# A fused graph-attention and expert kernel: one register load moved, one of four one-hot chunks made by GpSimd

**Profiler page.** One profiled execution on the slowest core, in us unless ns is written; L12 is line 12 of the kernel. 1 busy time (PEld: TensorE's weight loads), 2 busy tenths in 40 slices (PEclk: granted clock), 3 DMA queues, 4 the chain that ended last, 5 costly groups with the idle time before them and its releaser, 6 DMA issues.

```text
span 1467.8 us, 24338 instructions
## 1 busy us (share of the span) xinstructions
PE 1279.5 (87%) x7040; PEld 1131.3 (77%) x7041; DVE 899.7 (61%) x1802; ACT 506.3 (34%) x1009; POOL 565.0 (38%) x474
## 2 busy tenths in 40 slices
PE   5887787889998798989999992997899999999993
PEld 2544345469998587679999992897899999999993
DVE  5887898988885895658764561343354444444444
ACT  5978871157773276331111110111111111111110
POOL 4000000000000000760037765888987870663872
PEclk9989998999999899999999996898899999999996
DMA  5577400101100010884359866676666662653899
GB/s 203 197 289 296 165 1 6 52 22 37 39 0 1 0 38 17 267 279 153 108 190 410 319 197 232 206 225 213 206 228 210 214 209 95 191 193 126 196 243 325
DMA packets 102550, 242.18 MB, mean 165 GB/s; under 512 B 11665, under 2 KB 45339, under 8 KB 101852
## 3 DMA queue, kind: packets, MB, share of 16 engines
q1 hardware_dynamic: 67388, 136.47, 27.9%
q10 hardware_dynamic: 26784, 73.36, 14.1%
q0 software_dynamic: 8320, 31.63, 7.6%
HBM read 155.22 MB, written 86.19 MB: 164 GB/s over the span
## 4 chain that ended last, share of the span: by engine, by line
PE 35%; POOL 9%; DMA 7%; issue 5%; DVE 1%; POOLq 1%; SPq 0%; DVEq 0%; ACT 0%; ACTq 0%
PE banks L1630 19%; PE banks L1649 9%; POOL w_lo L1500 6%; DMA raw<-in_gWu 4%; POOL w_hi L1484 2%; PE banks L1617 2%; PE banks L1584 2%; DMA raw<-in_gWd 1%; PE banks L1638 1%; PE banks L1602 1%; DMA base_dram<-y 1%; DMA w_hi<-y_dram,place_i 0%; DMA y_dram<-y 0%; SPq L1378 0%; PE banks L1593 0%
## 5 line engine op out<-in xcount | busy, mean ns | idle before, releaser
L1500 POOL TENSOR_TENSOR w_lo<-raw,w_hi 128x768 fp32r<-128x768 f32 x162 | 301.8, 1863 | 181.0 <-PE banks L1630 90.1
L1630 PE MATMUL banks<-w_hi,x_hi 128*128 (+1 forms) x828 | 298.9, 361 | 51.4 <-POOL w_lo L1500 46.9
L1754 ACT CAST x_hi<-banks 128x384 fp32r<-128x384 f32 x140 | 67.3, 481 | 661.2 <-issue 200.7
L1630 PE MATMUL banks<-w_lo,x_hi 128*128 (+1 forms) x828 | 286.1, 346 | 0.0
L1630 PE MATMUL banks<-w_hi,x_lo 128*128 (+1 forms) x828 | 285.4, 345 | 0.0
L1630 PEld LDWEIGHTS banks<-w_hi,x_hi 128*128 128x128 f32 x828 | 161.2, 195 | 53.7 <-issue 52.0
L904 PEld LDWEIGHTS banks_a<-h,weights 128*128 128x128 f32 x1200 | 181.0, 194 | 20.8 <-DVE weights L1051 16.0
L904 PE MATMUL banks_a<-h,weights 128*128 128x194 f32 (+1 forms) x1200 | 183.9, 314 | 14.4 <-DVE weights L1051 13.7
L1630 PEld LDWEIGHTS banks<-w_lo,x_hi 128*128 128x128 f32 x828 | 161.5, 195 | 0.0
L1630 PEld LDWEIGHTS banks<-w_hi,x_lo 128*128 128x128 f32 x828 | 161.1, 195 | 0.1
L1484 POOL TENSOR_SCALAR w_hi<-raw 128x768 fp32r<-128x768 f32 x162 | 145.2, 896 | 3.1 <-DMA raw<-in_sWu 3.1
(11 more groups left out here) (261 smaller groups left out, 2115.4 us busy)
## 6 DMA issues: line engine op xcount, KB each, us to landing
list_dram<-h SPq DMA_DIRECT2D x5, 4656.0 KB, 14.0
x_row<-list_dram ACTq DMA_DIRECT2D x52, 388.0 KB, 3.8
raw<-in_gWg SPq DMA_DIRECT2D x96, 192.0 KB, 2.7
raw<-in_gWu SPq DMA_DIRECT2D x96, 192.0 KB, 3.5
raw<-in_gWd SPq DMA_DIRECT2D x48, 384.0 KB, 3.3
y_dram<-y ACTq DMA_DIRECT2D x48, 384.0 KB, 3.6
y_dram<-h SPq DMA_DIRECT2D x5, 1536.0 KB, 17.3
x_row<-xh_dram ACTq DMA_DIRECT2D x20, 384.0 KB, 3.8
```

The lines of the kernel that those rows point to most:

```text
L1500: nc.gpsimd.tensor_tensor(w_lo[:, b, q * D:(q + 1) * D], r, hi.bitcast(F32), ALU.subtract).then_inc(piece_cut, 1)
L1630: last = nc.tensor.matmul(ps[:, 0:I], rows[b][:, k, :], piece(buffer, w, k, which * I, I), start=(k == 0 and m == 0), stop=(k == KD - 1 an ...
L1754: nc.scalar.copy(x_hi[b][:, 3 * part:3 * part + 3, :], ps_x[:, 0:I]).then_inc(x_hi_ready, 1)
```

**Old kernel.**

| What | Before |
|---|---|
| Median of 3 runs | 1467.38 us (1461.14 to 1471.14) |
| The profiled execution: its time, its span | 1469.56 us, 1467.8 us |
| Mean granted clock of TensorE | 0.947 of full speed |
| Busy in 50 to 100 us: PE, DVE, ACT, POOL | 40.40, 40.60, 41.74, 0.00 us |
| Busy in 100 to 150 us: PE, DVE, ACT, POOL | 41.43, 42.24, 41.42, 0.00 us |
| First and last add to the counts (L459) | start at 22.3 and 218.7 us |
| Median of one: key one-hot L453, source `Abs` L288, add L459 | 316, 388, 570 ns |

**Task.**

```python
def gat_conv(x, src, dst, W, a_src, a_dst, bias, H, C, n):
    h = (x @ W).reshape(n, H, C)
    s_src = (h * a_src).sum(-1)
    s_dst = (h * a_dst).sum(-1)
    e = jax.nn.leaky_relu(s_src[src] + s_dst[dst], NEG_SLOPE)
    ee = jnp.exp(e - jax.ops.segment_max(e, dst, num_segments=n)[dst])
    alpha = ee / jax.ops.segment_sum(ee, dst, num_segments=n)[dst]
    out = jax.ops.segment_sum(alpha[:, :, None] * h[src], dst, num_segments=n)
    return out.reshape(n, H * C) + bias

out1 = gat_conv(x_norm, src, dst, W1, a_src1, a_dst1, b1, 4, 192, 1250)
out2 = gat_conv(out1, src, dst, W2, a_src2, a_dst2, b2, 2, 96, 1250)
```

**Patch.** VectorE's load of the place register moves from just ahead of the add to just behind the keys, ahead of the other work of the slot. ScalarE makes three of a group's four source chunks, in two steps as before. GpSimd makes the fourth in one `tensor_scalar` with `is_equal`; TensorE and the end of the stage wait for it as well. The first three groups' chunks come ahead of the spreading of the vectors, the next three are interleaved with the last three scalings of `W1`, and each one from the fifth group on waits until TensorE has used the buffer. The general path at the end, which these inputs don't take, still makes all four on ScalarE.

```diff
 # GpSimd
+                def last_chunk(g):
+                    nc.gpsimd.tensor_scalar(hot_src[g % RING][:, CHUNK - 1, :], column_ids[:, 0:P],
+                                            src_r[:, g * CHUNK + CHUNK - 1:(g + 1) * CHUNK], None, ALU.is_equal)\
+                        .then_inc(last_sources, 1)
+
                 pool.wait_ge(consts_made, 5)
+                pool.wait_ge(range_found, 1)
+                for g in range(SOURCES):
+                    last_chunk(g)
                 pool.wait_ge(vectors_out, 1)
...
-                for k in range(KD):
+                def scale_w1(k):
                     pool.wait_ge(b_done, k + 1)
                     nc.gpsimd.tensor_scalar(w1[:, k, :], w1[:, k, :], vector_cols[:, k:k + 1], 1.0, ALU.mult, ALU.mult)\
                         .then_inc(w1_scaled, 1)
+
+                for k in range(KD // 2):
+                    scale_w1(k)
+                for g in range(SOURCES, GROUPS):
+                    if g >= RING:
+                        pool.wait_ge(pairs_ready, g - RING + 1)
+                    last_chunk(g)
+                    if g < SOURCES + KD // 2:
+                        scale_w1(KD // 2 + g - SOURCES)
 # ScalarE
-                def sources(hot_s, g, signal, count):
-
-                    for c in range(CHUNK):
+                def sources(hot_s, g, signal, count, chunks=CHUNK - 1):
+
+                    for c in range(chunks):
...
-                    every = hot_s[:, :, :].rearrange("p c n -> p (c n)")
+                    every = hot_s[:, 0:chunks, :].rearrange("p c n -> p (c n)")
 # TensorE, for each group
                         pe.wait_ge(sources_ready, g + 1)
+                        pe.wait_ge(last_sources, g + 1)
 # VectorE, for each group
                             key_columns(hot_key[(g + 2) % RING], g + 2).then_inc(keys_ready, 1)
+                        base = dve.value_load(base_i[0:1, ds(g, 1)], min_val=0, max_val=NP - WIN)
                         if t == 0 and slot == 1:
...
                             project_out(t)
-                        base = dve.value_load(base_i[0:1, ds(g, 1)], min_val=0, max_val=NP - WIN)
                         dve.wait_ge(pairs_ready, g + 1)
```

More of the change, by code:

```diff
@@ L184, in edges_and_projection @@
         x0_ready = sem("x0_ready")
+        last_sources = sem("last_sources")
         b_spread = sem("b_spread")
@@ L324, in _ @@
                             act.wait_ge(gen_added, w * GROUPS + g + 2)
-                            sources(hot_src[0], g, gen_src, w * GROUPS + g + (GROUPS + 1))
+                            sources(hot_src[0], g, gen_src, w * GROUPS + g + (GROUPS + 1), CHUNK)
             @block.tensor
@@ L545, in _ @@
                 dve.wait_ge(sources_ready, GROUPS)
+                dve.wait_ge(last_sources, GROUPS)
                 wide = dve.value_load(base_i[0:1, LISTED:LISTED + 1], min_val=0, max_val=LISTED)
```

**After the run.** Run time went down by 1.1%.

| | Before | After |
|---|---|---|
| Median, runs of the comparison | 1468.28 us (1461.14 to 1471.14, 4) | 1451.55 us (1450.0 to 1452.41, 4) |
| Span of the profiled execution | 1467.8 us | 1449.5 us |
| First, third, last add to the counts start at | 22.26, 36.30, 218.74 us | 22.86, 36.18, 199.85 us |
| From the last add to the end of the span | 1249.1 us | 1249.6 us |
| VectorE busy of 100 us (60 to 160 us) | 80.86 us | 96.34 us |

The kernel became faster: ratio 0.9886, 95% interval 0.9856 to 0.9916. All of it comes from the loop of the 80 groups. From the third add on, when the loop has settled, it took 218.74 - 36.30 = 182.44 us before and 199.85 - 36.18 = 163.67 us after, 18.77 us less; the rest of the kernel kept its length within 0.5 us and passed the gain on.

A forecast was written before the change was run, and what follows sets the result against it. The prediction took VectorE to lead the first stage's loop of adds, with TensorE waiting for its keys. From 1467.4 us it took 12 us for the register load and added 4 us for GpSimd: 1459 us, range 1446 to 1473 us.

The forecast's parts named there:

- The direction and the mechanism: First-stage loop: VectorE leads, TensorE waits for its keys (29.5 us), and the register load delays the add; 1459 us from 1467.4.
- ScalarE's relief: First-stage loop: taking a source chunk from ScalarE, which waits 26.7 us for TensorE, was counted at nothing.
- the gain of the load: VectorE before the adds: loading the place register right behind the keys was to gain 12 us of 15.0 us idle.
- the choice of rows: VectorE's idle time before the adds: 10.8 us put down to issue and 4.2 us to the dots were counted.
- TensorE's pace taking some back: First-stage loop: TensorE's own pace, with the remaining wait for the dots, was to cut 15.0 us to 12 us gained.
- The wait for the dots themselves: VectorE between dots and add: this part of the 15.0 us idle was to stay after the load moved.
- The cost of GpSimd: Beside VectorE's keys and dots: of 77 GpSimd operations every second holds VectorE up some 0.1 us net, about 4 us.
- The rival that had every one stop VectorE for most of its length: First-stage loop: 80 GpSimd operations cost up to 32 us, kernel up to 1487 us; slower by over 1% had chance 0.12.
- The price of one GpSimd operation: GpSimd in the first-stage loop: operations of this width were taken at a median of 398 ns.
- its three outcomes: Whole kernel: faster by over 1% had chance 0.30, within 1% 0.58, slower by over 1% 0.12.

**Why the prediction was right in direction and short in size.**

The main cause of the outcome is the place of the register load in VectorE's part of the loop, the 80 groups of edges in the first stage. With the load alone moved, and nothing else of the change, the kernel took 1448.17 us against 1466.46 us, 0.9877 of before; with everything else of the change and the load in its old place it took 1468.81 us, 1.0019 of before.

**The direction and the mechanism were right.** The prediction said that VectorE leads the loop, that TensorE waits for its keys and not for ScalarE's sources, and that the load's latency stands between the end of other work and the add. VectorE's idle spells in front of the adds were 26.66 us before and 2.04 us with the load alone moved. The profile doesn't show the load itself, but the spells stand where its place in the code says. In the kernel before, of the adds that come straight behind the keys, with no wait for results in between, none had a spell of more than 0.2 us; those behind a wait for the dots had 0.83 or about 1.5 us; those behind the normalising operation, whose own 0.67 us can hide part of the load, had none or 0.65 to 0.67 us, except for one of 0.99 us.

**ScalarE's relief was counted at nothing, and is worth nothing.** The loop from the third add to the last takes 161.90 us with four chunks on ScalarE and 161.83 us with three, where GpSimd's remaking of the fourth is left out. ScalarE's waits for TensorE grew from 26.7 to 33.2 us with the change: work was taken from an engine that already waited.

**The term that was mis-sized is the gain of the load: 12 us predicted, 182.44 - 161.90 = 20.5 us measured.** The step that failed is the choice of rows. The prediction summed the lines that named issue (10.8 us) and the dots (4.2 us), and left out 10.6 us that the profile put down to TensorE's product, as if VectorE had really waited for TensorE there:

```profile
DVE counts L459 <- PE ps_c L342: 10.6, 11, 1.5
```

It hadn't. Those spells have the lengths of the others, 1.48 us against 1.50 us in the same place of a tile, and all of them vanished with the load moved alone. The deduction for TensorE's pace taking some back was wrong as well: all idle time in front of the adds fell from 27.0 to 5.0 us, by 22.0 us, and the way from the first add to the last by 21.6 us. With the load alone moved VectorE was busy 95.9 of 100 us in 60 to 160 us, so the bound became its own work. The wait for the dots themselves did stay, as the prediction said, with some 0.12 us at each.

**The cost of GpSimd was predicted at 4 us and measured at 1.8 us** in the loop: 163.67 us with its operations, 161.83 us with 76 of them left out. That GpSimd's operations hold VectorE up was right; the size, 0.1 us for every second one, stood in no row. With GpSimd's operations the keys went from 314 to 320 ns in the mean and the dots with `a_src` from 350 to 369 ns, while the batch-norm statistics, which read one operand, stayed at 545 and 546 ns, and the adds, which have one of their two operands in PSUM (the memory that TensorE writes to), at 570 ns. The Trainium skill, on the page "SBUF — State Buffer", section "Who interferes with whom", says that a `tensor_scalar` of VectorE in a two-port mode, and any VectorE instruction with two SBUF inputs, contends with a GpSimd instruction that reads SBUF, and that one blocks the other fully. The trace agrees for the dots, which have two operands in SBUF (the chip's working memory) and stretched, and for the statistics; in which mode the keys ran no run shows. But a hold-up was short or rare: 2.7 us more busy time over 76 GpSimd operations is 0.036 us for each, though the profile gives each some 0.73 us. The rival that had every one stop VectorE for most of its length, with 1487 us, did not come. The price of one GpSimd operation was also read wrong, from a float32 operation of the same width: 398 ns against a median of 704 ns for this one. That cost nothing, since GpSimd is three groups ahead and waits for TensorE.

Together: 1467.4 - 20.5 + 1.8 = 1448.7 us by the terms as measured, against 1451.55 us for the change and a prediction of 1459 us. The predicted range, 1446 to 1473 us, holds the time; the predicted gain of 8.4 us was half of the 16.7 us measured, and both terms erred to the same side. Of its three outcomes the prediction gave 0.58 to a time within 1% and 0.30 to the one that came, faster by over 1% (1.14%). The terms are each from one profiled execution, and the 2.9 us between 1448.7 and 1451.55 us are within the spread of the kernel before, 1461 to 1471 us.

**What stays open.** With the load in its old place, GpSimd's operations didn't lengthen the loop (182.36 against 182.44 us), though they stretched the dots there too (367 ns; the keys stayed at 314 ns). Why they cost nothing there wasn't isolated. The two loops differ in TensorE's clock as well: in the four tiles from 70 to 153 us, where the kernel before had a granted clock of 0.83 in 80 to 120 us and 0.91 in 120 to 160 us and this one 1.00, the loop was 0.4 us shorter, and outside them 0.3 us longer. Nor was a kernel measured with more GpSimd operations, which would show whether the cost grows with their number. And whether the full change is slower than the load alone isn't settled by the times, 0.9886 against 0.9877 with overlapping intervals; only the 1.8 us in the traces speaks for it.

**What to carry to other kernels.**

In this kernel a register load that stood behind a wait for the engine's own results was exposed, 0.83 to 1.5 us of idle time each, and the same load behind work that was still running cost next to nothing: put it ahead of such waits. When idle spells in front of one instruction repeat to a few hundredths of a microsecond under changing releasers, take the lengths as the evidence, list them one by one, and add up all of them, those put down to another engine too. Before an engine is relieved, see whether it waits: here ScalarE already stood waiting for TensorE and its relief gave nothing back, and the helper that took its work over cost the engine that leads 1.8 us.

**What the runs showed of the hardware.**

Three things had not been expected. The exposed part of the register load depends on the clearing stores, which the DMA engines write from SBUF to device memory. Behind the dots the add stood idle 0.83 us where the DMA engines were quiet (share 0.00, 1 GB/s) and about 1.50 us while stores ran at a share of 0.82 and 321 GB/s; when the stores were moved to later tiles the long spells moved along. It isn't DMA traffic of every kind: while weights were read into SBUF at a share of 1.03 and 397 GB/s (50 to 51 us of the kernel before) the spell was 0.84 us. What of the stores lengthens the load stays open. Since 0.12 us stays between dots and add with the load out of the way, the load shows some 0.7 us in quiet and 1.4 us under the stores. The page "DMA: Bandwidth & Descriptors" of the Trainium skill, section "Latency and other measured facts", gives a floor of about 600 ns for a `tensor_load`. The 0.7 us in quiet is near it; that this register load is such an operation no run here shows.

Second, VectorE's keys and dots and GpSimd's one-hot chunks ran side by side at a cost of 0.02 to 0.04 us for each GpSimd operation (1.84 us of the loop over 76 of them is 0.024 us, 2.7 us of busy time over 76 is 0.036 us). Yet in the kernel before one cast of 324 columns took 2.77 us, where a later one took 0.32 us, while GpSimd cleared a large array in an operation of 5.44 us. The runs don't tell how much of the difference is the length of GpSimd's operation.

Third, the granted clock of TensorE in 60 to 160 us was 0.90 before and 0.98 to 1.00 in the variants, of a full 2.4 GHz, with little trace of it in the loop's time. In the kernel before the four tiles from 70 to 153 us, each with stores beside it, took 20.59, 20.72, 20.69 and 20.64 us, and the granted clock was 1.00 in 60 to 80 us, 0.83 in 80 to 120 us and 0.91 in 120 to 160 us; with GpSimd's chunk alone and a clock of 1.00 they took 20.61, 20.55, 20.50 and 20.58 us. These tiles run from the add behind the first dots of one to that of the next; none of the four differed by more than 0.2 us.
